# Rounding each FFN block of a three-layer graph network directly behind its own GELU on ScalarE

## The diff under test

On ScalarE the rounding of block k moves from behind the GELU of block k + 1 to behind the GELU of block k. At k = 0 it comes after `prob_hi(v, 2)` and `prob_hi(v, 3)`; the rounding of block 7 moves into the loop, where it stands in the same place as before. No instruction is added or taken away.

```diff
                     if v and k == 0:
                         prob_hi(v, 2)
                         prob_hi(v, 3)
-                    if u and k > 0:
-                        hidden_hi(u, k - 1)
+                    if u:
+                        hidden_hi(u, k)
                     if w and w.layer == 0 and k == 2:
                         mask(w)
                     if prev and k in (3, 4) and not final(prev):
                         normalize2(prev, k - 3)
                     if u and old and last(old) and k == 2:
                         normalize3(old, 0)
-                if u:
-                    hidden_hi(u, FT - 1)
```

## What the kernel has to compute

```python
for l in range(3):
    scores = leaky_relu(si[:, :, None] + sj[:, None, :] + attn_b[l], 0.2)
    attn = softmax(where(mask, scores, -inf))
    h = layernorm(x + attn @ x, g1[l], beta1[l])
    ff = gelu(h @ W1[l] + b1[l]) @ W2[l] + b2[l]
    x = layernorm(h + ff, g2[l], beta2[l])
out = layernorm(x_first + x)
```

## Baseline

| | |
|---|---|
| median of 3 runs | 1688.54 us (1687.94 to 1688.58) |
| profiled execution | 1686.65 us, its span 1684.9 us |
| mean granted TensorE clock | 0.989 of full speed |
| PE busy | 1557.9 us (92%) |
| DVE busy | 1383.2 us (82%) |
| ACT busy | 1210.2 us (72%) |
| POOL busy | 1148.5 us (68%) |

### Its profile

One profiled execution on the slowest core, in us unless ns is written; L12 is line 12 of the kernel. 1 busy time (PEld: TensorE's weight loads), 2 busy tenths in 40 slices (PEclk: granted clock), 3 DMA queues, 4 the chain that ended last, 5 costly groups with the idle time before them and its releaser, 6 DMA issues.

```text
span 1684.9 us, 34698 instructions
## 1 busy us (share of the span) xinstructions
PE 1557.9 (92%) x10560; PEld 1411.2 (84%) x10560; DVE 1383.2 (82%) x3550; ACT 1210.2 (72%) x2095; POOL 1148.5 (68%) x1553
## 2 busy tenths in 40 slices
PE   3999999999999899999999999989999999999995
PEld 2888888888888888888888888878888888888885
DVE  6688878888888788887887888788888888888874
ACT  5677777777777677667777677667777777777753
POOL 3367767775676666665666566676777787877786
PEclk9899999999999999999999999999999999999998
DMA  6422242223221321122112211221122211221121
GB/s 209 157 88 76 76 137 89 76 85 129 89 76 60 107 86 51 51 69 83 51 52 80 72 51 51 97 80 64 51 82 81 90 64 65 87 101 63 64 64 51
DMA packets 72940, 137.13 MB, mean 81 GB/s; under 512 B 7216, under 2 KB 44976, under 8 KB 72752
## 3 DMA queue, kind: packets, MB, share of 16 engines
q1 hardware_dynamic: 72752, 134.90, 23.7%
HBM read 101.33 MB, written 33.55 MB: 80 GB/s over the span
## 4 chain that ended last, share of the span: by engine, by line
DVE 36%; PE 30%; issue 24%; POOL 4%; ACT 3%; DMA 1%; DVEq 1%; POOLq 0%; ACTq 0%; SPq 0%
PE ps_hid L771 10%; PE ps_acc L838 10%; DVE hid_lo L997 6%; PE ps_turn L785 5%; DVE dot_junk L900 5%; DVE h L981 4%; DVE dot_junk L903 3%; DVE score L916 3%; PE ps_turn L850 3%; DVE stats L958 3%; DVE mv L962 2%; POOL rstd L456 2%; ACT hid_hi L682 2%; DVE h L975 2%; DVE ps_acc L975 2%
## 5 line engine op out<-in xcount | busy, mean ns | idle before, releaser
L838 PE MATMUL ps_acc<-w_hi,hid_hi 128*128 128x256 f32 x1536 | 449.2, 292 | 66.4 <-DVE h L981 56.9
L838 PE MATMUL ps_acc<-w_hi,hid_lo 128*128 128x256 f32 x1536 | 434.3, 283 | 0.0
L838 PE MATMUL ps_acc<-w_lo,hid_hi 128*128 128x256 f32 x1536 | 434.3, 283 | 0.0
L675 ACT ACTIVATE hid<-ps_hid,b_col 128x512 f32<-128x512 f32 x384 | 263.1, 685 | 166.6 <-PE ps_hid L771 164.8
L838 PEld LDWEIGHTS ps_acc<-w_hi,hid_hi 128*128 128x128 f32 x1536 | 291.3, 190 | 81.2 <-DVE h L981 66.6
L771 PE MATMUL ps_hid<-ht_hi,w_hi 128*128 128x512 f32 x768 | 315.8, 411 | 0.0
L454 POOL TENSOR_TENSOR var<-mv,eps_t 128x2 f32<-128x2 f32 x224 | 70.1, 313 | 358.2 <-DVE mv L962 358.0
L771 PE MATMUL ps_hid<-ht_hi,w_lo 128*128 128x512 f32 x768 | 305.1, 397 | 0.0
L771 PE MATMUL ps_hid<-ht_lo,w_hi 128*128 128x512 f32 x768 | 304.6, 397 | 0.0
L997 DVE TENSOR_TENSOR hid_lo<-hid,hid_hi 128x512 fp32r<-128x512 f32 x288 | 263.3, 915 | 48.4 <-ACT hid_hi L682 48.1
L838 PEld LDWEIGHTS ps_acc<-w_lo,hid_hi 128*128 128x128 f32 x1536 | 292.1, 190 | 0.0
(11 more groups left out here) (75 smaller groups left out, 3497.3 us busy)
## 6 DMA issues: line engine op xcount, KB each, us to landing
adj_t<-in_adj SPq DMA_DIRECT2D x16, 1024.0 KB, 6.9
x_mid<-x_new SPq DMA_DIRECT2D x32, 512.0 KB, 3.0
no_edge<-masks SPq DMA_DIRECT2D x32, 512.0 KB, 4.7
x_t<-x_mid SPq DMA_DIRECT2D x32, 512.0 KB, 4.2
x_res<-x_mid SPq DMA_DIRECT2D x32, 512.0 KB, 5.2
x_t<-in_x SPq DMA_DIRECT2D x16, 512.0 KB, 6.3
masks<-no_edge SPq DMA_DIRECT2D x16, 512.0 KB, 3.0
x_res<-in_x SPq DMA_DIRECT2D x16, 512.0 KB, 7.3
```

The lines of the kernel that those rows point to most:

```text
L675: nc.scalar.activation(hid[:, k % G_RING, :], ps_hid[k % F1_BANKS][:, :], ACT.Gelu, bias=b1_col[:, u.layer, k:k + 1]).then_inc(hid_set, st ...
L838: mm = nc.tensor.matmul(ps_acc[pair][:, half * D:(half + 1) * D], g[:, k, cols], w[:, k, :], start=(n == 0), stop=(n == len(terms) - 1))
```

## Forecast, written ahead of the run

VectorE's wait for ScalarE's late rounding of block 0 was taken as the bound. 37.4 us from 45 slots plus 0.7 from the first FFN slot made 38.1 us, taking the median from 1688.54 to 1650.4 us, range 1646 to 1662.

## On the chip

The edit saved 2.3% of the run time.

The changed kernel takes **1648.94 us** (median of 4 runs, 1648.47 to 1649.45) against 1688.56 us of the kernel before in the same runs: a ratio of **0.9769 [0.9755, 0.9784]**, faster. Its profiled execution took 1648.55 us, with a span of 1646.7 us, so 38.1 us came out of the profiled time. The forecast was a median of 1650.4 us: 1.5 us more, since it took the median to lie 1.89 us above the profiled execution, and it lay 0.39 above it.

The account below looks back on a forecast made before the run.

Parts of the forecast that it names:

- What bounds the kernel: In each slot VectorE waits at block 0 for ScalarE's rounding, held behind GELU 1; mean wait 0.75 us.
- Block 0 and how often: At block 0, 0.77 us of wait and 0.08 of overlap gained in the slot shown; 37.4 us over 45 slots.
- VectorE stays the bound: In a layer 1 slot TensorE keeps 0.41 us idle, 1.77 before the change in layer 2, so the whole gain passes on.
- the wait for `h` falls to about 0.4 us: Sign of being right: TensorE's wait for VectorE's `h` falls from 1.2 to about 0.4 us.
- The first slot and the last ones: First FFN slot gains 0.7 us; the last slot nothing, with 1.2 us to both sides.
- The wait between a GELU and its rounding: On ScalarE each rounding starts 0.15 us after its GELU ends, costing 0.26 us more per block for seven blocks.
- For block 3 that is needed: Block 3's rounding left only 0.4 us before `hidden_lo`, so it must come earlier too; the change brings it 2.6 us sooner.
- Each 0.1 us more of this wait would cost 0.3 us at block 6: If ScalarE's cover at block 6 went, longer GELU-to-rounding waits would delay VectorE there threefold.
- ScalarE becomes the bound: Rival: long waits between GELU and rounding make VectorE late at block 6; at 1 us each, 1731 us; chance 0.03.
- GpSimd gives it back: Rival: VectorE's earlier work meets another GpSimd large-tile stretch; 0.4 us a slot leaves 1670 us, 1.02 us 1696; chance 0.07.

Follow-up runs that it names:

- the second trace: Trace of the changed kernel run once more with nothing altered: 1649.51 us, ratio 0.9779.
- one and the same edit on VectorE: Second residual and first pair's moments of `prev` put ahead of `prob_lo` 0 and 1: 1689.77 us on the kernel before, 1634.08 us on the changed kernel.
- the fastest kernel: Changed kernel with block 2's rounding behind block 3's, and the second residual and first pair's moments ahead of `prob_lo` 0 and 1: 1604.56 us, 0.9509.

## Looking back

### Why the prediction came out as it did

**What bounds the kernel: right, and shown.** All blocks but 0 moved gives nothing; the residual moved in the kernel before gives nothing; the wait at block 0 is what was paid for. Moving block 0 alone gives 32.8 us (1687.50 to 1654.73); block 3 in layer 0 brings 10.35 more, but only once block 0 has moved, and the other six take 4.6 back.

**Block 0 and how often: right.** 45 slots lost 37.40 us in one trace and 35.8 in the other, 0.83 and 0.80 each, against 37.4 as reckoned (0.75 of wait and 0.08 of overlap). That the first agrees to the last digit is luck. Both halves stand in the rows: no wait at 845.90, and a start 0.08 us before the end of `prob_lo`.

**VectorE stays the bound: right.** The prediction left TensorE 0.41 us of idle time in a slot of layer 1; measured 0.50. Its sign that the wait for `h` falls to about 0.4 us held less well: 32.1 us in 45 waits are 0.71 each, as layer 2 keeps about 1.3 us of idle time. Taking work out of VectorE's row gives on, down to TensorE's busy time.

**The first slot and the last ones: small terms, in part mis-sized.** The prediction took 0.7 us for the first FFN slot, from TensorE's wait of the earlier trace rows; it gave 0.06 in one trace and 0.60 in the other, so the traces don't settle this term. It took nothing for the last slot but one, from the earlier trace rows, and nothing with 1.2 us to both sides for the last; they gave 0.50 and 0.72, and about the same in the second trace. With the 0.48 us that the start took longer, where the change touches nothing, the first trace comes to -0.80 us against -0.7. That the sum fits to 0.1 us is in part such cancelling. What ends those slots was not tried.

**The wait between a GELU and its rounding: mis-sized, without effect.** The prediction took 0.15 us; the rows 816.88 and 817.66 give 817.66 - 817.57 = 0.09 us, so 0.20 per block over the 0.11 us of overlap of the earlier trace rows, and not 0.26. By the Trainium skill, Advanced Engine Details and Errata, section TRN2 Errata, The Read-Write Bubble, latency shows as a bubble between instructions: for a reader right behind its writer the trace agrees, with 0.09 us; where the next instruction is independent it overlaps by 0.11 us.

**"For block 3 that is needed": right in layer 0, not in the slot that it was read from.** The prediction read it from rows of layer 1. There the late rounding made a wait of 0.28 us that cost nothing, not the 0.45 us that the expectation made of it. In layer 0, of which it showed no row, the wait was 0.82 us and cost 0.67 us a slot, 10 us in all. Both hold with the other six roundings late; the changed kernel with block 3 alone left late was not run.

**"Each 0.1 us more of this wait would cost 0.3 us at block 6": the step that failed.** A wait of 0.63 us there cost nothing. The prediction took the duration of `hidden_lo` as fixed. The runs show that beside GpSimd's tile its end is fixed instead: the later start is followed by a shorter instruction, as long as it stays inside the same tile. The rival "ScalarE becomes the bound" was therefore priced too high.

**"GpSimd gives it back".** It didn't: the slow dot product keeps its place (1.50 us before, 1.51 after). The contention was the right thing to look at, but it was weighed only as a loss. Taking most of it away brings 37 us, as much as the change itself.

### What to carry to other kernels

Read the bound from the wait that ends last in a slot: ScalarE's busy share of 72% hid misplaced roundings that cost 2.3%, 1.9% of it by the one of block 0, and one and the same edit on VectorE was worth nothing before they were moved and 15 us after. Where two engines stretch each other's instructions, price a late start by its end, not by its start, and ask which instruction begins first, and by how much: moving one 1.3 us tile of GpSimd, with the additions queued behind it, by about 1.0 us brought as much as the change. (The tile started 817.99 - 815.38 = 2.61 us behind the start of block 1's rest, and 869.42 - 865.82 = 3.60 us then.) A slot that is emptied on one engine goes on shrinking only as far as the next one's busy time, here TensorE's 31.8 us in the fastest kernel.

### What the runs showed of the hardware

**The order of the starts decides, with a small margin.** A dot product of VectorE that started 0.10 us before GpSimd's 128x512 subtraction took 0.48 us; one that started 0.26 us behind it (818.25 against 817.99) took 1.51, and one that started 0.02 us before it took 1.60. In all the traces here, those that started up to 0.03 us before it were stretched, and those that started 0.07 us or more before it were not; none lies between. A subtraction of VectorE that starts inside GpSimd's ends about 0.55 us behind the end of GpSimd's: 0.54 (started 0.27 us into it, 1.57 us long), 0.55 (0.99 us into it, 0.85 long) and 0.55 (0.01 us into it, 1.84 long).

**Not every instruction is stretched.** The score at 827.15, which reads `ps_sj` in PSUM, took 0.68 us though GpSimd multiplied `x_new` at that time (826.63, above).

The Trainium skill, GPSIMD Engine Reference, section Specifications, says that GpSimd's SBUF interfaces are shared with VectorE, with contention for VectorE instructions that have two SBUF inputs. The trace agrees so far, with 1.51 us for a dot product that takes 0.48 elsewhere: the instructions that grow, the dot products and the rests, read tiles of SBUF alone. Block 7's rest, at 827.76 in the kernel after, took 0.68 us all the same. It started 0.07 us before the first of the two multiplications ended and 0.03 us before the second began. An end 0.55 us behind the first would come sooner than its own 0.68 us, so the rows fit the order of the starts; no run tried it.
